# Graph convolution, 8192 nodes: regrouping the output steps among the last chunks' products

## The edit

The two products of a step become two functions. On TensorE the steps between the products of the last three chunks are put in runs of one to three, with fewer and longer stretches of products; near the end some self products go ahead of the aggregate products. On VectorE `turn_x(2)` goes ahead of `collect(0)`, `turn_x(3)` goes behind the first part of `collect(3)`, and the outputs are divided otherwise among the collections.

```diff
-            def self_and_agg(f):
+            def self_product(f):
...
                 mm.then_inc(self_done, 1)
+
+            def agg_product(f):
+                u, j, m = f % 2, f // PIECES, f % PIECES
                 pe.wait_ge(collected, f + 1)
                 if f >= 2:
                     pe.wait_ge(relu_done, f - 1)
...
+            def self_and_agg(f):
+                self_product(f)
+                agg_product(f)
...
             pe.wait_ge(added, ADDS_BEFORE[SEQ])
-            products(n, range(0, 4))
-            self_and_agg(0)
-            products(n, range(4, 6))
-            self_and_agg(1)
-            products(n, range(6, 8))
-            self_and_agg(2)
-            products(n, range(8, every))
-            self_and_agg(3)
-            n, f = SEQ - CHUNKS + 2, PIECES
-            self_and_agg(f)
+            products(n, range(0, 7))
+            for f in range(0, 3):
+                self_and_agg(f)
+            products(n, range(7, every))
+            for f in range(3, 5):
+                self_and_agg(f)
+            n = SEQ - CHUNKS + 2
             pe.wait_ge(collected, 2 * PIECES)
             products(n, range(0, 4))
-            self_and_agg(f + 1)
-            products(n, range(4, 6))
-            self_and_agg(f + 2)
-            products(n, range(6, 8))
-            self_and_agg(f + 3)
-            products(n, range(8, every))
-            f = 2 * PIECES
-            self_and_agg(f)
+            for f in range(5, 7):
+                self_and_agg(f)
+            products(n, range(4, 7))
+            self_and_agg(7)
+            products(n, range(7, every))
+            for f in range(8, 11):
+                self_and_agg(f)
             pe.wait_ge(collected, 3 * PIECES)
-            half_products(0, range(0, 6))
-            self_and_agg(f + 1)
-            half_products(0, range(6, every))
-            self_and_agg(f + 2)
+            half_products(0, range(0, every))
+            self_product(11)
+            self_product(12)
+            agg_product(11)
+            agg_product(12)
             pe.wait_ge(collected, 3 * PIECES + PIECES // 2)
-            half_products(1, range(0, 6))
-            self_and_agg(f + 3)
-            half_products(1, range(6, every))
-            for f in range(OUTS - PIECES, OUTS):
-                self_and_agg(f)
+            half_products(1, range(0, every))
+            self_and_agg(13)
+            self_product(14)
+            self_product(15)
+            agg_product(14)
+            agg_product(15)
...
-            turn_x(0)
-            turn_x(1)
+            for j in range(3):
+                turn_x(j)
             dve.wait_ge(const_loaded, 5 * 16)
             dve.wait_ge(dinv_out_ready, QUARTERS)
             collect(0)
-            turn_x(2)
             for f in range(0, 3):
                 output(f)
             collect(1)
-            for f in range(3, 7):
+            for f in range(3, 8):
                 output(f)
+            collect(2)
+            for f in range(8, 11):
+                output(f)
+            collect(3, range(0, 2))
             turn_x(3)
-            collect(2)
-            output(7)
-            output(8)
-            collect(3, range(0, 2))
-            output(9)
-            output(10)
-            output(11)
+            for f in range(11, 13):
+                output(f)
             collect(3, range(2, 4))
-            for f in range(12, OUTS):
+            for f in range(13, OUTS):
                 output(f)
```

More of the change, by code:

```diff
@@ L439, in half_products @@
                         mm.then_inc(half_done, 1)
-            def self_and_agg(f):
+            def self_product(f):
                 u, j, m = f % 2, f // PIECES, f % PIECES
-                if f % PIECES == 0:
+                if m == 0:
                     pe.wait_ge(xt_ready, j + 1)
```

## The computation

```python
deg = jnp.sum(adj, axis=0) + 1.0
dinv = deg ** (-0.5)
adj_ = dinv[:, None] * adj * dinv[None, :]
out = adj_ @ (input @ weight) + input @ self_weight + bias
out = jax.nn.relu(out) + input
mu = jnp.mean(out, axis=-1, keepdims=True)
var = jnp.mean((out - mu) ** 2, axis=-1, keepdims=True)
return (out - mu) * jax.lax.rsqrt(var + 1e-5) * ln_gamma + ln_beta
```

## Where the time went without the edit

| what | value |
|---|---|
| time, median of 3 runs | 972.56 us (971.48 to 972.93) |
| profiled execution, its own time | 971.99 us |
| its span in the trace | 969.2 us |
| TensorE busy (PE) | 922.2 us, 95% |
| VectorE busy (DVE) | 827.4 us, 85% |
| ScalarE busy (ACT) | 716.4 us, 74% |
| GpSimd busy (POOL) | 296.9 us, 31% |
| chain that ended last, shares of the span | PE 84%, DVE 6%, SPq 4%, DMA 2%, POOL 2%, issue 1% |
| VectorE busy from 950 to 960 us | 9.93 of 10.00 us |
| TensorE busy from 950 to 960 us | 2.29 of 10.00 us |

### Profiler output for the unedited kernel

One profiled execution on the slowest core, in us unless ns is written; L12 is line 12 of the kernel. 1 busy time (PEld: TensorE's weight loads), 2 busy tenths in 40 slices (PEclk: granted clock), 3 DMA queues, 4 the chain that ended last, 5 costly groups with the idle time before them and its releaser, 6 DMA issues.

```text
span 969.2 us, 21802 instructions
## 1 busy us (share of the span) xinstructions
PE 922.2 (95%) x8576; PEld 455.0 (47%) x8576; DVE 827.4 (85%) x728; ACT 716.4 (74%) x2599; POOL 296.9 (31%) x503
## 2 busy tenths in 40 slices
PE   0989999999999999999999999999999999999992
PEld 0434444444444444444444444444444444445682
DVE  7999999888889879888888888898888898874897
ACT  6668778786878868877777878688688778780654
POOL 1332234133133133123122331331241232222677
PEclk9999999999999999999999999999999999999997
DMA  9999999998999979988898999899898998899313
GB/s 340 382 305 376 363 315 328 314 325 292 321 304 312 326 281 347 301 313 310 307 320 301 321 305 327 297 310 326 294 328 298 325 309 309 308 256 206 97 56 87
DMA packets 255174, 286.95 MB, mean 296 GB/s; under 512 B 39952, under 2 KB 252944, under 8 KB 255072
## 3 DMA queue, kind: packets, MB, share of 16 engines
q1 hardware_dynamic: 254912, 285.24, 87.4%
q0 software_dynamic: 160, 0.33, 0.1%
HBM read 281.35 MB, written 4.19 MB: 295 GB/s over the span
## 4 chain that ended last, share of the span: by engine, by line
PE 84%; DVE 6%; SPq 4%; DMA 2%; POOL 2%; issue 1%; ACT 0%; POOLq 0%; DVEq 0%
PE bank L421 82%; SPq L236 4%; DMA store<-in_adj_dram 2%; DVE store L596 2%; PE bank L451 1%; PE bank L460 1%; POOL dinv L314 1%; DVE agg L607 1%; DVE bank L670 1%; DVE partial L613 1%; PE bank L434 1%; POOL xs L320 0%; DVE stats L686 0%; DVE agg L642 0%; DVE store L679 0%
## 5 line engine op out<-in xcount | busy, mean ns | idle before, releaser
L421 PE MATMUL bank<-store,xs 32*128 32x512 f32 x8104 | 873.3, 588 | 4.7 <-DVE agg L605 2.1
L528 ACT ACTIVATE junk<-store 128x512 bf16<-128x512 f32 (+1 forms) x1253 | 665.2, 533 | 194.7 <-DVE store L596 115.3
L596 DVE STREAM_TRANSPOSE store<-store 128x1408 f32<-128x1408 f32 (+2 forms) x384 | 601.1, 1587 | 110.8 <-DMA store<-in_adj_dram 102.2
L421 PEld LDWEIGHTS bank<-store,xs 32*128 32x128 f32 x8104 | 413.7, 185 | 459.3 <-issue 447.6
L528 ACT ACTIVATION_READ_ACCUMULATOR junk<-store 128x1 f32 x1253 | 234.6, 187 | 0.0
L607 DVE TENSOR_TENSOR agg<-agg,bank 128x2048 f32<-128x2048 f32 x65 | 146.3, 2250 | 5.3 <-PE bank L421 5.3
L328 POOL COPY xs<-xs 32x1408 f32<-32x1408 f32 (+2 forms) x24 | 31.5, 1312 | 326.1 <-DMA xs<-in_x_dram 326.1
L320 POOL TENSOR_TENSOR xs<-xs,dinv 128x256 f32<-128x256 f32 (+3 forms) x72 | 67.2, 947 | 3.8
L314 POOL TENSOR_TENSOR dinv<-degree,minus_half 128x2 f32<-128x2 f32 (+3 forms) x48 | 59.0, 1230 | 1.9
L294 POOL TENSOR_TENSOR row_sum<-partial 128x11 f32<-128x11 f32 (+2 forms) x24 | 5.0, 207 | 178.4 <-ACT junk L528 166.5
L284 POOL TENSOR_TENSOR first_sum<-partial 128x11 f32<-128x11 f32 (+2 forms) x24 | 5.0, 209 | 104.1 <-ACT junk L528 104.1
(11 more groups left out here) (46 smaller groups left out, 195.5 us busy)
## 6 DMA issues: line engine op xcount, KB each, us to landing
store<-in_adj_dram SPq DMA_DIRECT2D x336, 704.0 KB, 6.9
store<-in_adj_dram SPq DMA_DIRECT2D x32, 576.0 KB, 8.8
store<-in_adj_dram SPq DMA_DIRECT2D x16, 448.0 KB, 7.0
store<-in_x_dram SPq DMA_DIRECT2D x16, 256.0 KB, 4.3
out_dram<-store SPq DMA_DIRECT2D x16, 256.0 KB, 2.3
xs<-in_x_dram SPq DMA_DIRECT2D x21, 176.0 KB, 2.8
xs<-in_x_dram SPq DMA_DIRECT2D x2, 144.0 KB, 6.0
xs<-in_x_dram SPq DMA_DIRECT2D x1, 112.0 KB, 6.5
```

Of the source, the lines that this page charges most:

```text
L421: mm = nc.tensor.matmul(to[:, q, :], xs[strip, k % 2, g, :], tiles[strip, :, SQ * g:SQ * g + SQ], start=g == 0 and not continues(n), stop= ...
L528: nc.scalar.activation(junk[:, count[0] % 2, 0:size].rearrange("p (t r) -> p t r", r=SQ), chunk_store(n)[:, tiles, SQ * g:SQ * g + SQ], AC ...
L596: nc.vector.transpose(here, here).then_inc(transposed, 1)
```

## A guess before measuring

VectorE and TensorE feed each other and VectorE's outputs close the chain; collection 1 stays at 905, then TensorE's lead brings the last output 1.1 us earlier. Forecast 971.5 us, likeliest with one GpSimd hold avoided or added, range 968.8 to 974.8.

## Timing with the edit

Change in run time: +0.23%.

The changed kernel took 974.32 us (median of 9 runs, 973.27 to 975.45) against 971.92 us for the kernel before, beside it (9 runs, 971.48 to 972.93): ratio 1.0023, 95% interval 1.0014 to 1.0031. It is slower, by 2.4 us. The profiled execution took 973.27 us, the shortest of the nine, so its trace, at 970.5 us against 969.2 us before, shows 1.3 us of the loss.

The account below looks back on a forecast made before the run.

Parts of the forecast that it names:

- The stretches of products, the third transposition and output 0: Twelve TensorE stretches become seven, freeing 2 us; 2.31 us transposition enters a 12.35 us wait; output 0 2.6 us later.
- The stop: Step 12's self product waits for the fourth transposition, until 938.4, holding step 11's aggregate product; output 11 near 940.6.
- The step that failed: Behind the fourth transposition, ending 938.4: output 11 near 940.6, last near 954.1; a step's pair of products takes 1.98 us.
- A second term of the sum: VectorE's outputs, 2.81 us each at least: output 5 near 913.7, output 7 near 920.4, outputs 8 to 10 from 926.4 to 934.8.
- The named way to a slower kernel: Four more GpSimd holds of VectorE on outputs 8 to 12, 3.6 us less 1.1: 975.0 us; chance of slower 0.25.
- the start of the last output: On VectorE, what counts for the time: 955.19 before, forecast near 954.1, 1.1 us less.

Follow-up runs that it names:

- the first part of the change: Kernel before with only the first two regrouped chunks changed (TensorE steps 0 to 8, VectorE outputs 0 to 7, third transposition): 975.72 us, 1.0037 of before.
- run 46: Not a run label: words of "could run 46 us earlier", said of the fourth transposition; changed kernel with it moved behind collection 0: 968.0 us.

## Afterwards

### Why the prediction was wrong

The forecast was 971.5 us, 1.1 us faster; measured was 2.4 us slower, 974.32 against 971.92 us. The time lies inside the stated range (968.8 to 974.8), but the direction was wrong. The main cause is the new place of one VectorE instruction, the fourth 2.3 us transposition of x, behind the first half of the last collection. TensorE's self product of step 12 waits for it: TensorE stands still for 3.76 us and then works at a granted clock of 0.50, so that two aggregate products take 3.58 us instead of 1.95. With that one instruction moved to a wait of VectorE 46 us earlier, the whole regrouped kernel took 968.0 us, 0.9956 of the time before (0.9943 to 0.9968) and 6.3 us less than as changed. So the regrouping with the transposition out of the way is worth about 4 us, and the place of the transposition cost about 6. The kernel before with that one move alone was not run. It had little to gain from it, as the transposition cost next to nothing where it was (below), and with the move and the first part of the change together the kernel took 971.92 us, no different from before.

Point by point:

- The stretches of products, the third transposition and output 0. The forecast said that the third transposition goes into a wait of VectorE and that seven groups ahead of output 0 take back about as much. Right: it ran at 879.92 us within the wait, output 0 started at 896.39 (forecast 897.0), and collection 1 at 904.76 (forecast 905).
- The stop. The forecast saw it: self product 12 waits for the transposition and holds aggregate product 11 behind it, with the transposition over at 938.4, output 11 near 940.6 and the last output near 954.1. The trace has 939.80, 942.83 and 957.13.
- The step that failed is the price of what comes behind the stop. From the end of the transposition to output 11 the forecast left 2.2 us, room for a self product and an aggregate product at the full clock of the kernel before, where such a pair took 1.98 us. Measured were 3.03 us to output 11 and, for the two aggregate products behind the stop, 1.63 us more than at full clock. In the output stage before, TensorE stood still for at most 0.62 us until 950 us, so its rows there held no price for work after a long stop. A kernel that filled the stop with useless products kept the clock at 1.00 and took 972.56 us, 1.8 us less than the changed one. With one of the two aggregate products put ahead of the stop the kernel took 972.69 us. The Trainium skill, "TensorE: Matmul & The Clock Gate", Part 1, lists a half and a full rate of the clock, set by how busy the engine has been recently; the trace agrees, with 1.00, a stop, and 0.50. The forecast named no rival of this kind.
- A second term of the sum was too small. Counted from collection 0, the last output came 3.45 us later than forecast (68.61 us against 65.16). About 1.6 of it lies behind the transposition, the half clock. The other 1.8 is mostly holds of VectorE by GpSimd, an operation of VectorE that lasts until one of GpSimd ends. Some 0.8 was lost before output 8: outputs 5 to 7 each had one operation held for 0.87 to 1.05 us, and the forecast's 10.3 us for these three (8.4 at 2.81 us each) left room for two. Another 1.0 was lost between output 8 and the end of the transposition, nearly all of it one hold, 1.04 us instead of 0.16, in output 10. The half clock and these holds together turn the forecast gain into the loss of the trace.
- The named way to a slower kernel, four more holds by GpSimd, was not it; its price, 975.0 us, also lay outside the forecast's own range. The trace has four holds against three before, 3.4 us in all against 3.0, and the whole change with the transposition moved early, 968.0 us, has five. They account for part of the miss of the sum, but for little of the difference between before and after.
- Putting that one instruction back takes the loss away but brings no gain, which I had expected after the result. In the old kernel the place ahead of collection 2 was next to free (collection 2 still waited 0.42 us for TensorE behind it). Put back there in the regrouped kernel it stops TensorE for 3.06 us, with half clock behind, and the kernel takes 972.03 us, no different from before; I had expected 970.8. Which place is free depends on which engine is ahead, and the regrouping changed that.
- The forecast counted only the start of the last output. What follows that start became 0.64 us shorter (13.37 us against 14.01), a gain that it did not have. Its cause stays open.

What stays open is the exact split in the median run. The profiled execution of the changed kernel is its shortest, 973.27 us, and the only one with a trace. The other runs were up to 2.2 us longer, the longest three at a mean granted clock of 0.988 against its 0.992. That would fit a longer stretch at half clock, which is not shown.

### What to carry to other kernels

Place an instruction that another engine needs by where its own engine waits, and look for that wait again after each regrouping: here a transposition that could run 46 us earlier needed only to move into the wait for the first output. Its old place was no substitute once the engines around it had shifted: 972.03 us there, 968.0 in the early place. When TensorE's work is gathered into long runs, price each long stop between them twice, for the wait and for the work behind it at half clock (here 3.76 and 1.63 us), and read the granted clock by stretches, since "busy" counts slow work as work. A change of several parts can hide a gain of 4 us behind one misplaced instruction of 2.3 us, and one part tried alone can be slower than the whole: the first part of this one, with the transposition still ahead of collection 2, took 975.72 us.

### What the runs showed of the hardware

- Stops of TensorE of 3.76 us (the changed kernel), 3.06 us (the transposition put back ahead of collection 2) and 2.87 us (aggregate product 11 put ahead of self product 12) were each followed by a stretch at a granted clock of 0.50, from about the second product behind the stop on; stops of 0.87 us (the changed kernel) and 0.64 us (the first part of the change with the transposition moved early) were not. With the stop of 3.76 us filled by useless matmuls the clock stayed at 1.00.
- In the traces before, after and with the transposition moved early, GpSimd held VectorE's minus_mean operation, and once the var_eps operation beside it (1.28 us, in the kernel before), only where it reads mean_var from the on-chip store. In steps 12 to 15 its input lies in the accumulator banks, and there it ran in 0.14 to 0.16 us, even in the middle of a GpSimd operation. From the changed kernel, GpSimd and then VectorE; the first GpSimd row ends when the held operation of 934.51 us shown above ends:

```profile
934.25 1.27 POOL L380 TENSOR_TENSOR store<-store,gamma_sb 128x512 f32<-128x512 f32 x1
...
958.75 1.26 POOL L384 TENSOR_TENSOR store<-store,beta_sb 128x512 f32<-128x512 f32 x1
```
```profile
959.01 0.14 DVE L664 TENSOR_SCALAR minus_mean<-bank 128x4 f32<-128x4 f32 x1
```

The Trainium skill, "SBUF — State Buffer", "Who interferes with whom", says that VectorE and GpSimd share one pair of ports under an exclusive lock, that a tensor_scalar can take it in its two-port mode, and that whoever comes second is blocked for the whole instruction. The held rows agree (0.16 us became 1.04, ending with GpSimd's operation); the row of 959.01 us shows that the operation with its input in the accumulator was not held. No run changed that place alone.
